# A three-layer interaction network: setup matmuls in pairs of 64 rows, another order of loads, and first rolls straight from x

## The chip, the cores and the metric

The kernel runs on one core of a Trainium2 chip. The metric is the time of one execution in microseconds of device time, lower is better. The profile adds one execution with a record of every instruction; its span runs from the first to the last instruction.

## The reference

```
def _cin_layer(W, b, xk, x0):
    return jnp.einsum('ohm,bhd,bmd->bod', W, xk, x0) + b[None, :, None]
h1 = _cin_layer(W1, b1, x0, x0)
h2 = _cin_layer(W2, b2, h1, x0)
h3 = _cin_layer(W3, b3, h2, x0)
stacked = jnp.concatenate([h1, h2, h3], axis=1)
y = stacked.sum(axis=2) @ W_out + b_out
```

x0 is 512 x 32 x 64 (batch, field, embedding), W1 64x32x32, W2 and W3 64x64x32, `W_out` 192x1. All is fp32.

## The kernel before

**What is computed.** Since the output is one number per batch element, the kernel folds the weights first. v is W3 contracted with W_out's third part, G is W2 contracted with v and W_out's second part. Together with W1 they give quadratic forms of x. Each form is written with squares and products of sums of fields that lie a fixed distance apart ("rolls"), and one set of 128-column weights then turns four tiles of such terms, and a tile of x and x squared, into 128 rows. ACT squares these rows (`uv`), DVE sums them over the embedding, and a few matmuls at the end gather y.

**Accuracy.** The large matmuls run in fp32r. Each operand is split into a rounded part (`_hi`) and the rest (`_lo`), and three of the four products are kept: `w_hi` with `z_hi`, `w_lo` with `z_hi`, `w_hi` with `z_lo`.

**Chunks.** x comes in 8 granules of 128 partitions (32 fields times 4 quads) and 1024 columns. A granule has four chunks, one per quad g, 32 chunks in all. For a chunk SP copies x four times onto 128 partitions (`rep`, four DMAs into `x_rep`), and the four kinds rounded x, rest of x, rounded square, rest of the square from `parts` into `stack` (`stack_kinds`, four DMAs). In the chunk c:

- TensorE: `roll(c+1, CC)` (two fp32r matmuls with the 0/1 matrix `rolls` over `stack` into PSUM `sums`), `lows` (four matmuls over `stack`), tiles CC and AC (six matmuls each), `roll(c+1, DD)`, tiles DD and AD.
- ACT: squares of `sums` (`z_hi`, then in place the full square), the rounded products AC, `uv_out`.
- DVE: products of `sums` and `x_rep` (AC, AD), the rests of the squares (`square_low`), sums of uv and x.
- POOL: rests of the products (`low_of`), rounding of AD (`ad_high`), and in the third and fourth chunk of a granule the rests of a later granule's x and square (`x_low`, `sq_low`).

The order on each engine is written out by hand and each engine works strictly in that order. `roll(n, t)` may overwrite `sums` only when DVE has made the rest of the squares of chunk n-1 (`LO[t]`).

**The start.** SP loads W3 in two halves, x of granule 0, W2, x of granule 1, waits for x, then issues rep and stack of chunk 0, 1, 2, 3 in turn. ACT's queue loads the columns of W_out, W1, `rolls_f` and `turns` (128 KB and 256 KB). On TensorE, L571 makes v: 64 matmuls with 64 rows and 32 columns of weights and one streamed column, the first half of them from W3's first half. (An fp32 matmul shows as two passes.) DVE copies v into `v_w2`. L580 makes G: 32 matmuls of 64 rows and 64 columns with 49 streamed columns, into four PSUM banks. ACT splits x, then copies G bank by bank beside W1 into `rows` (L370 to L377; POOL has put W1 there, L280). DVE builds the 16 symmetric weights `sym` (L484 to L498), TensorE turns them (L590, `turn`), ACT and DVE split the result into `w_hi` and `w_lo` (L384, L388, L501, L505). `turn_late` (L603 to L613) makes the weights of `lows` and `beta` inside chunk 0; in it stand `v_rep`, a repeated v, `w_sq` and `low`. In chunk 0 the order on TensorE is a special one (L657 to L674).

## Time and profile before

| | us |
|---|---|
| median of 3 runs | 267.2 (266.28 to 267.45) |
| the profiled execution's own time | 267.14 |
| its span | 265.3 |
| TensorE (PE) busy | 254.1 (96%) |
| weight loads (PEld) busy | 211.1 (80%) |
| DVE, ACT, POOL busy | 202.1, 216.2, 224.6 |

The page cuts the span into 40 slices; in TensorE's row the first three read 3, 8 and 7 tenths, all from the fourth to the thirty-ninth 9. Engines in the rows: PE is TensorE's matmul, PEld its weight load, DVE VectorE, ACT ScalarE, POOL GpSimd, SPq SyncE's DMA issue. L580 is line 580 of the kernel. A matmul's record is longer than its turn, since matmuls are pipelined; the chain of waits shows the turns.

### The profile page before, as it was taken

What the parts mean: (1) busy time and instruction counts of PE and PEld (TensorE: products, weight loads), DVE (VectorE), ACT (ScalarE), POOL (GpSimd) and SP (SyncE); (2) the same over time, 40 slices, a digit from 0 to 9 for tenths busy, and PEclk for the clock granted to TensorE, in tenths of its full rate; (3) what the DMA queues carried; (4) which work ended last, traced back from release to release, by engine and by line L of the source; (5) the groups of instructions that cost most, each with busy time, mean ns of one, the idle gap of its engine ahead of it and who ended that gap; (6) DMA issues with size and microseconds to landing.
All of it is one profiled execution on the core that took longest, in us unless ns stands there. A gap on an engine that the chain in (4) does not pass through costs nothing.

```text
span 265.3 us, 3964 instructions
## 1 busy us (share of the span) xinstructions
PE 254.1 (96%) x1246; PEld 211.1 (80%) x1246; DVE 202.1 (76%) x211; ACT 216.2 (81%) x238; POOL 224.6 (85%) x125
## 2 busy tenths in 40 slices
PE   3879999999999999999999999999999999999996
PEld 3778677888888888888888888888888888888885
DVE  0034779868887889978887888799887888888892
ACT  2196678998889988998889988998899888887762
POOL 6342589899989999899989998999989998877880
PEclk9999999999999999999999999999999999999999
DMA  5978998887777857685769767685764576700000
GB/s 133 261 175 206 207 228 200 198 193 190 175 161 159 195 124 169 148 189 127 169 147 206 170 148 169 149 190 137 169 150 113 129 178 158 161 0 0 0 2 0
DMA packets 29951, 39.67 MB, mean 150 GB/s; under 512 B 21216, under 2 KB 21360, under 8 KB 29872
## 3 DMA queue, kind: packets, MB, share of 16 engines
q1 hardware_dynamic: 29184, 38.82, 64.0%
q10 hardware_dynamic: 528, 0.66, 0.9%
q8 instruction: 8, 0.13, 0.2%
q0 software_dynamic: 224, 0.01, 0.1%
q14 instruction: 7, 0.06, 0.1%
HBM read 5.91 MB, written 0.00 MB: 22 GB/s over the span
## 4 chain that ended last, share of the span: by engine, by line
PE 91%; DMA 4%; DVE 2%; ACT 2%; SPq 1%; issue 0%; DVEq 0%
PE acc L639 22%; PE acc L635 22%; PE acc L636 21%; PE sums L560 11%; PE acc L629 5%; PE acc L630 5%; DMA x_all<-x 4%; PE acc L580 3%; PE acc L590 1%; SPq L209 1%; DVE uv_sum L546 1%; DVE parts L475 0%; DVE sym L484 0%; ACT parts L323 0%; ACT z_hi L345 0%
## 5 line engine op out<-in xcount | busy, mean ns | idle before, releaser
L276 POOL TENSOR_TENSOR z_lo<-z,z_hi 128x1024 fp32r<-128x1024 f32 x64 | 154.0, 2411 | 23.1 <-ACT z_hi L345 20.5
L465 DVE TENSOR_TENSOR z_lo<-sums,z_hi 128x1024 fp32r<-128x1024 f32 x64 | 78.1, 1220 | 35.2 <-ACT sums L339 34.9
L635 PE MATMUL acc<-z_hi,w_hi 128*128 128x512 f32 x256 | 100.1, 391 | 0.3 <-DVE w_lo L505 0.2
L636 PE MATMUL acc<-z_hi,w_lo 128*128 128x512 f32 x256 | 99.6, 389 | 0.0
L338 ACT ACTIVATE z_hi<-sums 128x1024 fp32r<-128x1024 f32 x62 | 63.7, 1027 | 25.9 <-DVE z L460 25.9
L460 DVE TENSOR_TENSOR z<-sums,x_rep 128x1024 f32<-128x1024 f32 x64 | 77.9, 1217 | 1.8 <-PE sums L560 1.4
L639 PE MATMUL acc<-z_lo,w_hi 128*128 128x512 f32 x256 | 79.1, 389 | 0.0
L339 ACT ACTIVATE sums<-sums 128x1024 f32<-128x1024 f32 x62 | 63.4, 1022 | 0.0
L635 PEld LDWEIGHTS acc<-z_hi,w_hi 128*128 128x128 f32 x256 | 48.2, 188 | 11.1 <-DVE w_lo L505 0.6
L636 PEld LDWEIGHTS acc<-z_hi,w_lo 128*128 128x128 f32 x256 | 48.2, 188 | 9.9
L639 PEld LDWEIGHTS acc<-z_lo,w_hi 128*128 128x128 f32 x256 | 48.0, 188 | 9.9
L560 PE MATMUL sums<-stack,rolls 128*128 128x512 f32 x128 | 40.5, 400 | 0.1
L470 DVE TENSOR_REDUCE uv_sum<-uv 128x1024 f32 (+1 forms) x31 | 37.5, 1209 | 0.0
L351 ACT ACTIVATE uv<-acc,beta 128x1024 f32<-128x1024 f32 x31 | 34.4, 1110 | 0.0
L345 ACT ACTIVATE z_hi<-z 128x1024 fp32r<-128x1024 f32 x32 | 33.6, 1050 | 0.0
L272 POOL CAST z_hi<-z 128x1024 fp32r<-128x1024 f32 x32 | 33.4, 1044 | 0.0
L560 PEld LDWEIGHTS sums<-stack,rolls 128*128 128x128 f32 x128 | 23.9, 192 | 6.2 <-issue 1.2
L629 PE MATMUL acc<-stack,low_hi 128*128 128x512 f32 x64 | 24.9, 389 | 0.0
L630 PE MATMUL acc<-stack,low_lo 128*128 128x512 f32 x64 | 24.9, 389 | 0.0
L259 POOL TENSOR_TENSOR parts<-x_all,parts 128x1024 fp32r<-128x1024 f32 x7 | 16.8, 2406 | 6.3 <-ACT parts L323 6.3
L264 POOL TENSOR_TENSOR parts<-parts 128x1024 fp32r<-128x1024 f32 x7 | 16.9, 2410 | 0.0
L323 ACT ACTIVATE parts<-x_all 128x1024 fp32r<-128x1024 f32 (+1 forms) x8 | 8.4, 1048 | 7.3 <-DMA x_all<-x 7.3
(78 smaller groups left out, 123.0 us busy)
## 6 DMA issues: line engine op xcount, KB each, us to landing
x_rep<-x_all SPq DMA_DIRECT2D x128, 128.0 KB, 2.3
stack<-parts SPq DMA_DIRECT2D x128, 128.0 KB, 2.3
x_all<-x SPq DMA_DIRECT2D x8, 512.0 KB, 4.6
x_all<-W SPq DMA_DIRECT2D x2, 256.0 KB, 5.2
x_all<-W SPq DMA_DIRECT2D x1, 512.0 KB, 11.4
z<-W ACTq DMA_DIRECT2D x1, 256.0 KB, 6.4
turns<-turns_in ACTq DMA_DIRECT2D x1, 256.0 KB, 8.9
rolls_f<-rolls_in ACTq DMA_DIRECT2D x1, 128.0 KB, 6.1
```

Source lines behind the costliest of these rows:

```text
L276: nc.gpsimd.tensor_tensor(z_lo[:, s, t, :], z[:, s, t - AC, :], z_hi[:, s, t, :].bitcast(F32), ALU.subtract).then_inc(LO[t], 1)
L338: nc.scalar.activation(z_hi[:, s, t, :], bank, ACT.Square).then_inc(rounded, 1)
L339: nc.scalar.activation(bank, bank, ACT.Square).then_inc(whole, 1)
L460: nc.vector.tensor_tensor(z[:, s, t - AC, :], flat(sums[:, t - AC, :, :]), x_rep[:, ng, :], ALU.mult).then_inc(ac_done if t == AC else ad_ ...
L465: nc.vector.tensor_tensor(z_lo[:, s, t, :], flat(sums[:, t, :, :]), z_hi[:, s, t, :].bitcast(F32), ALU.subtract).then_inc(LO[t], 1)
L470: nc.vector.tensor_reduce(uv_sum[:, g, bass.ds(G * BJ, BJ)], uv[:, s, :].rearrange("p (j d) -> p j d", d=EMB), AX_X, ALU.add).then_inc(sum ...
L560: mm = nc.tensor.matmul(sums[:, t, h, :], rolls[:, t, :], stack[:, g, h * BANK:(h + 1) * BANK], start=True, stop=True)
L629: nc.tensor.matmul(out(h), low_hi[:], cut, start=start, stop=False)
L630: mm = nc.tensor.matmul(out(h), low_lo[:], cut, start=False, stop=False)
L635: nc.tensor.matmul(out(h), w_hi[:, t, :], cut, start=start, stop=False)
L636: nc.tensor.matmul(out(h), w_lo[:, t, :], cut, start=False, stop=False)
L639: return nc.tensor.matmul(out(h), w_hi[:, t, :], z_lo[:, s, t, h * BANK:(h + 1) * BANK], start=False, stop=t == AD)
```

## The change

- **Setup matmuls.** W3 and W2 lie in SBUF with one half of their columns on partitions 0 to 63 (`up`) and the other on 64 to 127 (`down`). v is made by 32 pairs of matmuls, each 64 rows and 32 columns, one of the pair on each half and each into its own PSUM bank; G by 32 pairs in the same manner (`g_psum` and `g_psum_low`), so with twice as many matmuls of half the width. The pairs of v wait for both halves of W3. DVE and ACT each copy half of v (`v_copied`, `v_copied_low`) and half of G (`g_copied`, `g_copied_low`); POOL makes the repeated rows of G in one copy (`long_g`).
- **Loads.** SP's order is W3, W2 (two halves each), x of granule 0, a wait for it, rep 0, x of granule 1, rep 1, half of `turns`, half of `rolls_f`, rep 2, stack 0, stack 2, rep 3, stack 1, stack 3. ACT's queue loads the two columns of W_out twice, W1, 64 KB of a third roll matrix and 64 KB of `turns`, of which ACT makes the halved copy itself.
- **First rolls.** Chunks 0 and 1 don't wait for `stack`: `first_roll` multiplies unsplit fp32 x from `x_rep` with the third roll matrix, 32 rows for each of the four halves (CC and DD, two of 512 columns each). So chunk 0 needs `stack` only for `lows`. In chunk 1 `lows` stands behind tile DD.
- **Moved work.** POOL instead of ACT and DVE rounds granule 0's x and makes its rests. ACT's work for granule 1 (`x_high`, `square_high`, `square_full`), the rounding of `rolls` and `v_rep` go behind the splitting of the first weights. ACT instead of POOL rounds AD in chunks 0 to 2.

The core of the diff:

```diff
-    rolls = np.concatenate([is_x & sums(col, row, t) for t in (CC, DD)], 1)
+    first = np.where(row < 2 * FIELDS, sums(col, row, CC), sums(col, row, DD))
+    rolls = np.concatenate([is_x & sums(col, row, t) for t in (CC, DD)] + [first], 1)
...
-    turns = np.concatenate([mix, mix / 2, *excess], 1)
+    turns = np.concatenate([mix, *excess], 1)
...
         G_BANKS, G_FIELDS, SPAN = 4, FIELDS // 4, BANK * 4 // FIELDS
-        g_psum = acc[UNITS:P].rearrange("p a (b c) -> p a b c", c=SPAN)
+        g_psum = acc.rearrange("p a (b c) -> p a b c", c=SPAN)
+
+        g_psum_low = sums.rearrange("p a h (b c) -> p (a h) b c", c=SPAN)
+        up, down = slice(0, UNITS), slice(UNITS, P)

...
+            for half, some in enumerate((up, down)):
+                sp.dma_start(w3_sb[some, :], w3_dram[:, half * MM:(half + 1) * MM]).then_inc(w3_in[half], 16)
+            for half, some in enumerate((up, down)):
+                sp.dma_start(w2_sb[some, :], w2_dram[:, half * MM:(half + 1) * MM]).then_inc(w2_in[half], 16)
             load_x(0, x0_in)
-            sp.dma_start(w2_sb, W2.rearrange("o h m -> o (h m)")).then_inc(w2_in, 16)
+            sp.wait_ge(x0_in, 16)
+
+            rep(0, 0)
             load_x(1, x_in)
-            sp.wait_ge(x0_in, 16)
-            for g in range(QUADS):
-                rep(0, g)
-                stack_kinds(0, g, 0)
+            rep(0, 1)
+            sp.dma_start(turns[:, EXCESS_C:, :].rearrange("p t c -> p (t c)"), turns_in[:, P:]).then_inc(excess_in, 16)
+            sp.dma_start(rolls_f[up, 0:2 * P], rolls_in[up, 0:2 * P]).then_inc(rolls_in_sb, 16)
+            rep(0, 2)
+            stack_kinds(0, 0, 0)
+            stack_kinds(0, 2, 0)
+            rep(0, 3)
+            stack_kinds(0, 1, 0)
+            stack_kinds(0, 3, 0)
...
+            pool.wait_ge(x0_in, 16)
+            nc.gpsimd.tensor_copy(parts[:, 0, 0, :].bitcast(F32R), x_cols(0)).then_inc(x0_hi_done, 1)
+            pool.wait_ge(x0_hi_done, 1)
+            nc.gpsimd.tensor_tensor(parts[:, 0, 1, :].bitcast(F32R), x_cols(0), parts[:, 0, 0, :],
+                                    ALU.subtract).then_inc(x_lo_done, 1)

             pool.wait_ge(x_lo_done, 1)
+            pool.wait_ge(g_copied, 2)
+            pool.wait_ge(g_copied_low, 2)
+            nc.gpsimd.tensor_copy(rows[down, FIELDS:WIDE, 0:WIDE], rows[down, 0:HALF, 0:WIDE]).then_inc(long_g, 1)
+            pool.wait_ge(long_g, 1)
+
+            pool.wait_ge(sym_done, 6)
+            sq_low(0, 0)
+            low_of(0, 0, AC)
+            low_of(0, 0, AD)
             x_low(1, 1)
-            pool.wait_ge(sq_lo_done, 1)
-            sq_low(1, 1)
-            low_of(0, 0, AC)
-            ad_high(0, 0, True)
-            low_of(0, 0, AD)

...
-                    ad_high(n, s, first and g == 0)
+                    if not (first and g < 2):
+                        ad_high(n, s)
...
+            act.wait_ge(v_done, 1)
+            for at in (FIELDS, UNITS + FIELDS):
+                some = slice(at, at + FIELDS)
+                nc.scalar.activation(v_w2[some, 0:FIELDS], acc[FIELDS:UNITS, 1, 0:FIELDS], ACT.Copy).then_inc(v_copied_low, 1)
+                nc.scalar.activation(v_w2[some, FIELDS:WIDE], acc[FIELDS:UNITS, 1, 0:HALF], ACT.Copy).then_inc(v_copied_low, 1)
+            act.wait_ge(x0_in, 16)
             square_high(0, 0)
+
+            def q_weights(bank):
+
+                some = slice(UNITS, UNITS + FIELDS)
+                act.wait_ge(g_done, bank + 1)
+                nc.scalar.activation(rows[some, G_FIELDS * bank:G_FIELDS * (bank + 1), 0:WIDE],
+                                     g_psum[some, bank, :, 0:WIDE], ACT.Copy).then_inc(g_copied, 1)
+                nc.scalar.activation(low[some, 0:2, G_FIELDS * bank:G_FIELDS * (bank + 1)],
+                                     g_psum[some, bank, :, WIDE].unsqueeze(1).to_broadcast((FIELDS, 2, G_FIELDS)),
+                                     ACT.Copy).then_inc(linear_done, 1)
...
                                  ).then_inc(low_done, 1)
+            x_high(1, 1)
             act.wait_ge(ad_done, 1)
+            ad_high(0, 0, True)
             nc.scalar.activation(flat(sums[:, DD, :, :]), flat(sums[:, DD, :, :]), ACT.Square).then_inc(dd_full, 1)
+            act.wait_ge(rolls_in_sb, 16)
+            nc.scalar.activation(rolls[up].rearrange("p t c -> p (t c)"), rolls_f[up, 0:2 * P], ACT.Copy).then_inc(rolls_ready, 1)
+            act.wait_ge(v_copied, 4)
+            act.wait_ge(v_copied_low, 4)
+            nc.scalar.activation(v_rep[:], v_w2[up, 0:FIELDS].unsqueeze(1).to_broadcast((UNITS, QUADS, FIELDS)), ACT.Copy
+                                 ).then_inc(v_whole, 1)
+            square_high(1, 1)
...
                         squared(n, s, CC, early)
                         ac_high(n, s, early)
+                    if early:
+                        square_full(1, 1)
+                    if first and g < 2:
+                        ad_high(n, s, early)
...
-                                    ALU.subtract).then_inc(sq_lo_done, 1)
+            for at in (0, UNITS):
+                some = slice(at, at + FIELDS)
+                nc.vector.tensor_copy(v_w2[some, 0:FIELDS], acc[0:FIELDS, 0, 0:FIELDS]).then_inc(v_copied, 1)
+                nc.vector.tensor_copy(v_w2[some, FIELDS:WIDE], acc[0:FIELDS, 0, 0:HALF]).then_inc(v_copied, 1)
+
+            some = slice(UNITS + FIELDS, P)
+            for bank in range(G_BANKS):
+                dve.wait_ge(g_done, bank + 1)
+                nc.vector.tensor_copy(rows[some, G_FIELDS * bank:G_FIELDS * (bank + 1), 0:WIDE],
+                                      g_psum_low[some, bank, :, 0:WIDE]).then_inc(g_copied_low, 1)
+                nc.vector.tensor_copy(low[some, 0:2, G_FIELDS * bank:G_FIELDS * (bank + 1)],
+                                      g_psum_low[some, bank, :, WIDE].unsqueeze(1).to_broadcast((FIELDS, 2, G_FIELDS))
+                                      ).then_inc(linear_done_low, 1)

             def both_orders(to, base, distances):
...
                 pe.wait_ge(w3_in[half], 16)
-                for m in range(FIELDS):
-                    mm = nc.tensor.matmul(acc[some, 0, m:m + 1], w3_v[:, m, some], w3_col[UNITS:P, :], start=True, stop=True)
+
+            for m in range(FIELDS):
+                nc.tensor.matmul(acc[0:FIELDS, 0, m:m + 1], w3_v[up, m, :], w3_col[up, :], start=True, stop=True)
+                mm = nc.tensor.matmul(acc[FIELDS:UNITS, 1, m:m + 1], w3_v[down, m, :], w3_col[down, :], start=True, stop=True)
             mm.then_inc(v_done, 1)

-            pe.wait_ge(w2_in, 16)
-            pe.wait_ge(w2_col_in, 16)
-            pe.wait_ge(v_copied, 2)
...
                 for m in range(G_FIELDS * bank, G_FIELDS * (bank + 1)):
-                    at = (m % G_FIELDS) * SPAN
-                    mm = nc.tensor.matmul(acc[UNITS:P, bank, at:at + WIDE + 1], w2_v[:, m, :], v_w2[:], start=True, stop=True)
+                    at = m % G_FIELDS
+                    nc.tensor.matmul(g_psum[UNITS:UNITS + FIELDS, bank, at, 0:WIDE + 1], w2_v[up, m, :], v_w2[up, :],
+                                     start=True, stop=True)
+                    mm = nc.tensor.matmul(g_psum_low[UNITS + FIELDS:P, bank, at, 0:WIDE + 1], w2_v[down, m, :], v_w2[down, :],
+                                          start=True, stop=True)
                 mm.then_inc(g_done, 1)
...
-            pe.wait_ge(rolls_ready, 1)
-            roll(0, 0, 0, CC, True)
-            roll(0, 0, 0, DD, True)
-
-            pe.wait_ge(consts_in, 16)
+
+            def first_roll(n, t):
+                for h in range(HALVES):
+                    k = HALVES * t + h
+                    some = slice(FIELDS * k, FIELDS * (k + 1))
+                    mm = nc.tensor.matmul(sums[:, t, h, :], rolls_f[some, 2 * P:], x_rep[some, n, h * BANK:(h + 1) * BANK],
+                                          start=True, stop=True)
+                mm.then_inc(c_rolled if t == CC else d_rolled, 1)
+
+            pe.wait_ge(first_rolls_in, 16)
+            pe.wait_ge(rep_in[0], 16 * QUADS)
+            pe.wait_ge(linear_done_low, G_BANKS)
+            pe.wait_ge(g_copied_low, G_BANKS)
+            first_roll(0, CC)
+            first_roll(0, DD)
...
-                        roll(c + 1, N, ng, CC, False)
+                        pe.wait_ge(rep_in[1], 16 * QUADS)
+                        first_roll(1, CC)
                         turn_late()
                         all_rest(AC)
                         all_rounded(AD)
                         all_rest(DD)
-                        roll(c + 1, N, ng, DD, False)
+                        first_roll(1, DD)
                         pe.wait_ge(low_ready, 1)
+                        pe.wait_ge(stack_in[0], 16 * KINDS)
                         lows(False)
...
                         all_rest(AD)
                         continue
+                    late = first and g == 1
+                    if late:
+                        pe.wait_ge(rolls_zero, 1)
+                        pe.wait_ge(rolls_ready, 1)
                     if not final:
                         roll(c + 1, N, ng, CC, False)
-                    if not (first and g < 2):
-                        pe.wait_ge(uv_ready, c - 1)
-                    lows(True)
-                    tile(CC)
+                    if late:
+                        all_rounded(CC, True)
+                        all_rest(CC)
+                    else:
+                        if not (first and g < 2):
+                            pe.wait_ge(uv_ready, c - 1)
+                        lows(True)
+                        tile(CC)
                     tile(AC)
                     if not final:
                         roll(c + 1, N, ng, DD, False)
                     tile(DD)
+                    if late:
+                        pe.wait_ge(stack_in[1], 16 * KINDS)
+                        lows(False)
                     if final:
```

## Rows read from the trace of the kernel before

**Rows 1.** Windows: stretch, its us, busy us of each engine, TensorE's granted clock, DMA share, GB/s

```profile
0.00:10.00 10.00, 5.36 (x96) 5.39 (x97) 0.11 (x1) 1.54 (x2) 5.65 (x14) 1.00 0.81 200
100.00:200.00 100.00, 100.00 (x443) 82.51 (x442) 84.99 (x84) 89.69 (x94) 95.39 (x49) 1.00 0.71 162
```

**Rows 2.** Chain of waits, 0 to 45 us: start, duration, what

```profile
2.28 10.28 DMA x_all<-x
...
15.21 7.31 PE acc L580 x64
...
22.55 0.49 ACT x_all L370
...
23.14 1.09 DVE sym L484 x2
...
25.31 1.66 PE acc L590 x6
...
26.99 0.49 ACT w_hi L388
...
31.07 0.46 PE sums L560 x2
31.54 0.31 PE acc L608 x2
...
32.49 0.22 PE acc L612 x2
```

**Rows 3.** DMA view, 0 to 40 us: GB/s by slice of 1 us; issues, KB, us to landing

```profile
GB/s 0 0 160 179 193 217 234 285 359 370 180 131 236 204 143 85 201 209 188 229 201 213 205 197 201 209 221 197 213 201 201 205 193 225 197 166 272 368 221 123
...
x_rep<-x_all SPq DMA_DIRECT2D x20, 128.0 KB, 2.4
```

**Rows 4.** View of line 209, the two loads of W3

```profile
L209 SPq DMA_DIRECT2D x_all<-W x2: 629/714/799, 0.8 to 1.4; - x2
...
DMA to landing us min/median/max: 3.8/5.2/6.7
```

**Rows 5.** Instructions by line and form, 0 to 45 us: busy us, mean ns; idle before

```profile
L276 POOL TENSOR_TENSOR z_lo<-z,z_hi 128x1024 fp32r<-128x1024 f32 x5 | 12.0, 2408 | 9.1 <-ACT z_hi L345 8.9
L571 PE MATMUL acc<-w_col,x_all 64*32 64x1 f32 x128 | 7.3, 192 | 4.6 <-DMA x_all<-W 4.6
...
L272 POOL CAST z_hi<-z 128x1024 fp32r<-128x1024 f32 x3 | 3.1, 1042 | 0.0
...
L280 POOL COPY x_all<-z 64x1024 f32<-64x1024 f32 x1 | 1.0, 1031 | 3.3 <-DMA z<-W 3.3
```

**Rows 6.** Timeline of ACT: start, duration, line, what, count [idle before, releaser]

```profile
15.43 0.40 ACT L360 ACTIVATE rolls<-rolls_f 128x256 fp32r<-128x256 f32 x1
15.74 0.29 ACT L362 ACTIVATE v_rep<-v_w 64x128 f32<-64x128 f32 x1
15.98 1.06 ACT L323 ACTIVATE parts<-x_all 128x1024 fp32r<-128x1024 f32 x1
16.94 1.04 ACT L326 ACTIVATE parts<-x_all 128x1024 fp32r<-128x1024 f32 x1
...
30.82 1.01 ACT L403 ACTIVATE sums<-sums 128x1024 f32<-128x1024 f32 x1 [0.91 <-DVE z L460]
...
37.71 1.03 ACT L338 ACTIVATE z_hi<-sums 128x1024 fp32r<-128x1024 f32 x1 [1.45 <-DVE z L460]
...
43.93 1.03 ACT L338 ACTIVATE z_hi<-sums 128x1024 fp32r<-128x1024 f32 x1 [0.44 <-DVE z L460]
```

**Rows 7.** Timeline of SP's DMA issues, same columns

```profile
19.00 2.49 SPq L196 DMA_DIRECT2D x_rep<-x_all  x4
```

**Rows 8.** Timeline of DVE, 43 to 48 us

```profile
43.81 1.21 DVE L470 TENSOR_REDUCE uv_sum<-uv 128x16 f32<-128x1024 f32 x1
...
46.40 1.22 DVE L465 TENSOR_TENSOR z_lo<-sums,z_hi 128x1024 fp32r<-128x1024 f32 x1
```

**Rows 9.** Timeline of TensorE at 48 us: the roll of chunk 3's DD

```profile
48.41 0.62 PE L560 MATMUL sums<-stack,rolls 128*128 128x512 f32 x2
```

More of the change, by code:

```diff
@@ L265, in sq_low, with ad_high @@
                                         ALU.subtract).then_inc(sq_lo_done, 1)
-            def ad_high(n, s, first):
+            def ad_high(n, s):
                 pool.wait_ge(ad_done, n + 1)
-                if not first:
-                    pool.wait_ge(used[AD], n - 1)
+                pool.wait_ge(used[AD], n - 1)
                 pool.nop(nofuse=True)
@@ L302, in granule @@
                     low_of(n, s, AC)
-                    ad_high(n, s, first and g == 0)
+                    if not (first and g < 2):
+                        ad_high(n, s)
                     low_of(n, s, AD)
+                    if first and g == 0:
+                        sq_low(1, 1)
                     if g >= 2 and ahead:
@@ L311, in _, with ad_high @@
         def _(act):
-            act.dma_start(w3_col[UNITS:P, :], W_out[2 * UNITS:3 * UNITS, :]).then_inc(w3_col_in, 16)
-            act.dma_start(v_w2[:, WIDE:WIDE + 1], W_out[UNITS:2 * UNITS, :]).then_inc(w2_col_in, 16)
+            for some in (up, down):
+                act.dma_start(w3_col[some, :], W_out[2 * UNITS:3 * UNITS, :]).then_inc(w3_col_in, 16)
             act.dma_start(w1_sb.rearrange("p r c -> p (r c)"), W1.rearrange("o h m -> o (h m)")).then_inc(w1_in, 16)
-            act.dma_start(rolls_f[:], rolls_in).then_inc(rolls_in_sb, 16)
-            act.dma_start(turns[:].rearrange("p t c -> p (t c)"), turns_in).then_inc(consts_in, 16)
+            for some in (up, down):
+                act.dma_start(v_w2[some, WIDE:WIDE + 1], W_out[UNITS:2 * UNITS, :]).then_inc(w2_col_in, 16)
+            act.dma_start(rolls_f[:, 2 * P:], rolls_in[:, 2 * P:]).then_inc(first_rolls_in, 16)
+            act.dma_start(turns[:, MIX, :], turns_in[:, 0:P]).then_inc(mix_in, 16)
+            def ad_high(n, s, first):
+                act.wait_ge(ad_done, n + 1)
+                if not first:
+                    act.wait_ge(used[AD], n - 1)
+                nc.scalar.activation(z_hi[:, s, AD, :], z[:, s, 1, :], ACT.Copy).then_inc(ad_hi, 1)
             def x_high(G, slot):
-                if isinstance(G, int) and G == 0:
-                    act.wait_ge(x0_in, 16)
-                else:
-                    act.wait_ge(x_in, 16 * G)
+                act.wait_ge(x_in, 16 * G)
                 nc.scalar.activation(parts[:, slot, 0, :].bitcast(F32R), x_cols(G), ACT.Copy).then_inc(x_hi_done, 1)
@@ L355, in _ @@
             nc.scalar.activation(low[0:UNITS, 2:4, :], low[0:UNITS, 0:2, :], ACT.Square).then_inc(table_in, 1)
-            x_high(0, 0)
-            square_high(0, 0)
-            square_full(0, 0)
-            act.wait_ge(rolls_in_sb, 16)
-            nc.scalar.activation(rolls[:].rearrange("p t c -> p (t c)"), rolls_f[:], ACT.Copy).then_inc(rolls_ready, 1)
-            act.wait_ge(v_copied, 2)
-            nc.scalar.activation(v_rep[:], v_w2[:, 0:FIELDS].unsqueeze(1).to_broadcast((UNITS, QUADS, FIELDS)), ACT.Copy
-                                 ).then_inc(v_whole, 1)
@@ L364, in _ @@
-            x_high(1, 1)
-            square_high(1, 1)
-            square_full(1, 1)
-            for bank in range(G_BANKS):
-                act.wait_ge(g_done, bank + 1)
-                nc.scalar.activation(rows[UNITS:P, G_FIELDS * bank:G_FIELDS * (bank + 1), 0:WIDE],
-                                     g_psum[:, bank, :, 0:WIDE], ACT.Copy).then_inc(g_copied, 1)
-                nc.scalar.activation(low[UNITS:P, 0:2, G_FIELDS * bank:G_FIELDS * (bank + 1)],
-                                     g_psum[:, bank, :, WIDE].unsqueeze(1).to_broadcast((UNITS, 2, G_FIELDS)),
-                                     ACT.Copy).then_inc(linear_done, 1)
-                if G_FIELDS * bank < HALF:
-                    nc.scalar.activation(rows[UNITS:P, FIELDS + G_FIELDS * bank:FIELDS + G_FIELDS * (bank + 1), 0:WIDE],
-                                         g_psum[:, bank, :, 0:WIDE], ACT.Copy).then_inc(g_copied, 1)
+            act.wait_ge(mix_in, 16)
@@ new lines, in _ @@
+            nc.scalar.activation(turns[:, MIX_HALF, :], turns[:, MIX, :], ACT.Copy, scale=0.5).then_inc(half_ready, 1)
+            act.wait_ge(v_done, 1)
[3 more added lines that the diff above has]
+                nc.scalar.activation(v_w2[some, FIELDS:WIDE], acc[FIELDS:UNITS, 1, 0:HALF], ACT.Copy).then_inc(v_copied_low, 1)
@@ L572, in _ @@
             mm.then_inc(v_done, 1)
[L574 to L576 removed]
+            pe.wait_ge(w2_col_in, 32)
+            pe.wait_ge(v_copied, 4)
+            pe.wait_ge(v_copied_low, 4)
+            for half in range(2):
+                pe.wait_ge(w2_in[half], 16)
             for bank in range(G_BANKS):
                 for m in range(G_FIELDS * bank, G_FIELDS * (bank + 1)):
[L579 to L581 removed]
@@ L603, in turn_late @@
             def turn_late():
+                pe.wait_ge(excess_in, 16)
                 pe.wait_ge(sq_copied, 2)
```

51 lines of the change are left out of this document (27 added, 24 removed).

## The prediction

> **What bounds the kernel now.** I read the page's busy shares first and then the windows view, to see when TensorE is busy: from 100 to 200 us for all 100 us, in the first 10 us for half of them [rows 1]. So the steady part is fixed by TensorE's own work, 32 chunks of 32 matmuls, about 7.25 us a chunk, of which the change touches only the rolls of two chunks. Only the start can give anything, and a lead won there counts only if no other engine takes it back before the steady part.
>
> The chain of waits shows the start [rows 2]. The x of granule 0 lands at 12.56. ACT rounds it, DVE makes its low part, and because DVE works in order, its copies of v into `v_w2` stand behind that: the 64 passes of L580 start at 15.21, though the passes that make v (L571) had ended near 12. L580 runs to 22.5; then come ACT's last copy of G (22.55), DVE's building of `sym` (from 23.14), the turns (L590, to 26.97), and ACT's copy of three turned weights at 26.99. I call that copy's start T0; it is my yardstick, for behind it ACT, DVE and TensorE go through the same list in both kernels, with insertions.
>
> **The change, part by part.** The sum is made on the profiled execution: span 265.3, own time 267.14, which is 0.06 under the median of the runs, 267.2. The 1.8 us around the span stay.
>
> *x of granule 0.* It now goes out behind W2 as well as W3. In the slices of 1 us of the DMA view [rows 3] those from 2 to 9 add up to 2.0 MB; x's last bytes fall about there, and it counted as landed at 12.56, 2.5 us later. What now stands ahead of x's end is 1.97 MB: W3, W2 and x with 0.52 each, W1 0.26, and 0.13 of constants on ACT's queue (0.39 before). At the old rates x lands at 12.5. But the slices of 359 and 370 had two full queues, and ACT's is emptier now: with 220 GB/s, about slices 5, 6 and 12, the 1.44 MB left at 5 us last until 11.5, and with 2 to 2.5 for landing X is 13.5 to 14.0. I take X = 13.1, between them, and keep 12.2 to 14.5. The x of granule 1 goes out behind the first rep; it is used at 24, which hides it.
>
> *v and G.* W3's second half landed 6.7 us after its issue at 1.4 [rows 4], at 8.1; the pairs need both halves, so v starts there instead of at 4.6. An L571 pass (64 rows, 32 columns of weights) takes 7.34/128 = 57.3 ns [rows 5], an L580 pass (64 columns) 7.31/64 = 114 ns [rows 2]: twice the columns, twice the time. G's passes become 32 columns wide and twice as many. No row shows two passes in different row halves at once. Bounds for a pair: 57.3 ns, side by side (no lower, since one pass alone takes that), and 114.6, in turn. I take the lower, since the two use different rows, columns and PSUM banks, and keep both. v is 64 pairs of passes, 3.7 us, to 11.8; DVE and ACT copy it beside each other, four small copies each, 0.5 (ACT's larger v_rep took 0.24 until the next instruction began [rows 6]); G takes another 3.7, to 16.2 with a few waits; its last copies end at 16.7.
>
> The Trainium skill (TensorEngine Tiling (Array Packing), Key Properties) says that different tiles can load weights and multiply in parallel; the same page, under Instruction Overhead, says that a matmul of one column lasts as long as one of 60, and not to take tiling from a dimension that is small already. By the first the sum stays as it is; by the second v, with its one column, gains nothing and the time is that of rival 1 below. No run here shows either yet.
>
> *What now starts `sym`.* POOL gets x's rounding, x's low part and the new copy `long_g` in a row: a cast of 1.04, a subtraction of 2.41, and 64x768 copied at the pace of 1.03 for 64x1024, 0.8 [rows 5]. With waits that is X + 4.4 = 17.5. ACT has two squares, 0.96 from one to the next [rows 6], and four copies of 0.49 as at 22.55 [rows 2]: X + 3.9. So POOL ends last: `sym` starts at 17.5 instead of 23.14, and G's 16.7 has 0.8 to spare.
>
> *First rolls.* rep(0,0) needs 2.5 us for four issues [rows 7], the last at X + 1.9, and lands 2.4 later [rows 3]: X + 4.3. An fp32 matmul with 128 columns takes 0.22 (L612, two passes), so 0.88 with 512, against 0.23 for one matmul of the old roll (L560, two in 0.46) [rows 2]. For a roll of two halves that is 0.46 as before at best, 0.88 side by side, 1.76 in turn; I take 0.88, as for v and G. Both rolls end at X + 6.1, the first turn at X + 6.5, `sym` is whole 2.15 after its start (23.14 to 25.31) at X + 6.55, and 1.68 later, as from L590's start to 26.99, T0 is X + 8.28 = 21.4. Before it was 26.99: **5.6 us earlier**.
>
> *What ACT gives back.* Before, ACT did x_high, square_high and square_full of granule 1, the rolls' rounding and v_rep ahead of T0. All now stand behind it, and ad_high of chunks 0 to 2 comes over from POOL. ACT's squares and copies of 1024 columns follow each other in 0.95. From the old rows [rows 6], in us from T0:
> - x_high(1,1) fills the old gap ahead of DD's square (3.83). ad_high(0) puts 0.95 before it, then come the rolls' copy and v_rep: v_whole at 6.3. turn_late waits for it on TensorE, with all that is queued behind it there, and starts at 6.35 instead of 4.5 (L608 [rows 2]); low_hi, beta and ACT's loop are 1.87 late.
> - Chunk 1: ad_high(1) stands between product AD and DD's square. square_full(1,1) lies in a wait. DD's square starts at 13.55; it was 10.72 (37.71). Its low part on DVE ends at 16.75 and lets roll(2,DD) go: TensorE stands still there for some 2 us.
> - Chunk 2: CC's squares at 15.42 and 16.35, DVE's low part and product AD to 19.77, ad_high(2) at 19.8, uv_out 20.75, DD at 21.8 instead of 16.94 (43.93). DVE has sum_uv, sum_x and the next product ahead of DD's low part, 2.6 us from 43.81 to 46.40 [rows 8]; they can begin when uv is out, at 21.85. So DD's low part ends at 25.8, before at 20.63 (47.62).
> - roll(3,DD) then starts at 25.87. Before it stood at 48.41 [rows 9], which is 21.42. TensorE itself is ready at 25.55.
>
> So 4.45 of the 5.6 are given back. Behind this ACT and DVE are 0.4 ahead of before, TensorE 1.16, and before they had 0.8 of slack there (47.62 against 48.41), so nothing stops TensorE again. In one formula: X + 8.28 + 25.87 - 48.41 = X - 14.26 = -1.16 us, and 267.14 - 1.16 = **266.0 us**.
>
> *Costed at nothing.* SP's first round of reps and stacks ends near 37; stack(1,0) is in by 46 and needed at 50. stack(0,0) lands at 28 to 30 and is needed at 32, stack 1 at 37 and needed at 40. Without this cover each late microsecond costs one. POOL loses three casts (3.1) and gains sq_low(0,0) ahead of its first low part; each of its results is ready over 1 us before its use. The doubled column loads are four-byte rows beside megabytes. The halving of MIX lies in ACT's idle time before 12.
>
> **The rivals.**
> 1. *Pairs of passes overlap only in part* (slower). With p ns a pair, G is ready at 9.4 + 0.128 p and passes POOL's 17.5 from p = 63; from p = 72 the change loses. At 86, halfway, or with v in turn and G side by side, `sym` starts at 20.4, T0 is 24.3, and the time 268.9. For it: L571 streams one column and still needs 57 ns, so its time is loading or issuing, which need not double up. Against: other rows, other banks.
> 2. *They don't overlap at all* (slower). `sym` starts at 24.1, T0 is 28.0, the same insertions follow: +5.4, 272.5 us; with the rolls in turn too, 274.2. A lower granted clock in the setup would look alike; against that it is 1.00 in the first 10 us too, behind 4.6 us without a matmul [rows 1].
> 3. *The rolls of four times 32 rows run in turn.* They end at X + 7.8, T0 moves by 1.6: 267.6 us. The rolls of chunk 1 hide in the waits above.
> 4. *Less is given back* (faster). x lands at 12.2, or one of the three waits on ACT's list is shorter than I make it: -2 to -3.3, 264 to 265. For it: the waits stand in series on three engines, and I let each end as late as the rows allow. Against: ACT's added 5 us are all on rows.
>
> **How the numbers follow.** Chances: forecast 0.50, rival 1 0.17, rival 2 0.08, rival 3 0.10, rival 4 0.15. The forecast alone spans 264.9 to 267.4, by X. A measurement of this kernel can tell about 0.5%, 1.3 us, from no change: faster is under 265.9, slower over 268.5. Faster: 0.22 of the forecast and 0.14 of rival 4, 0.36. Same: 0.28 of the forecast, 0.05 of rival 1, 0.08 of rival 3, 0.41. Slower: the rest, 0.23. The range 264.2 to 269.8 leaves out the best of rival 4, all of rival 2 and the worst of rival 1, under 0.2 together.
>
> **What would show it.** Right: the passes of v start near 8 and last 3.7 us, G's 3.7; `sym` starts near 17.5, right behind POOL's `long_g`; ACT's copy of three weights stands near 21.4; TensorE waits in chunk 0 for v_rep and in chunk 1 for DVE's low part of DD. Wrong: G's copies ending after `long_g`; x landing outside 12.2 to 14.5; TensorE without a gap between 26 and 40, which would mean a gain of 3 us or more; a granted clock under 1 before 20 us.

## The result: 1.3% slower

| | before | after |
|---|---|---|
| median of 4 runs on one chip, us | 266.7 (266.3 to 267.5) | 270.0 (268.9 to 270.3) |
| ratio to before, 95% interval | | 1.013 (1.010 to 1.016) |
| profiled execution: own time, span | 267.14, 265.3 | 270.3, 268.4 |
| T0, ACT's copy of three turned weights [rows 2] | 26.99 | 23.47 |
| roll(3,DD) on TensorE [rows 9] | 48.41 | 50.86 |
| from there to the end of the span | 216.9 | 217.5 |

The forecast was 266.0 us with a range to 269.8, so the sign was wrong and the range just missed. The lead at T0 is 3.5 us instead of the 5.6 forecast. Up to roll(3,DD) 6.0 us are given back instead of 4.45, and 0.65 more are lost behind it: -3.52 + 5.97 + 0.65 = +3.10, the difference of the spans.

The windows view of after, in the columns of [rows 1]. The steady part is as before, TensorE busy for all 100 us. New is a fall of the granted clock behind 30 us to 0.50, TensorE's lower level (1.2 GHz):

```profile
0.00:10.00 10.00, 3.17 (x112) 3.20 (x114) 0.38 (x2) 1.54 (x2) 4.74 (x12) 1.00 0.69 156
20.00:30.00 10.00, 7.38 (x34) 4.04 (x34) 7.39 (x13) 8.29 (x14) 5.96 (x3) 1.00 0.83 196
30.00:32.00 2.00, 1.58 (x11) 1.59 (x12) 1.32 (x2) 1.15 (x3) 2.00 (x2) 0.92 0.95 217
32.00:34.00 2.00, 2.00 (x6) 1.52 (x6) 0.29 (x1) 1.97 (x4) 1.49 (x1) 0.50 0.90 207
34.00:36.00 2.00, 2.00 (x8) 0.82 (x6) 1.23 (x1) 2.00 (x3) 0.69 (x1) 0.73 0.88 203
36.00:40.00 4.00, 4.00 (x18) 3.11 (x17) 2.77 (x3) 2.54 (x4) 2.91 (x2) 1.00 1.04 250
...
100.00:200.00 100.00, 100.00 (x443) 82.57 (x442) 84.24 (x83) 88.98 (x93) 95.33 (x49) 1.00 0.71 163
```

The 1.00 of the first row is not a measured full level. The trace of after holds a record of the granted clock only from 18.01 on, the trace of before only from 26.93 on, each beginning with the full level, and the view prints 1.00 where there is no record. The instructions tell more. The turns are the same eight passes in all versions; their durations in ns (shortest, median, longest) in before, in after and in the run e3 below, whose record reads 0.50 from 18.16 to 24.98:

```profile
L590 PE MATMUL acc<-turns,sym x8: 415/421/579, 24.3 to 26.5; 128*128 128x128 f32 x8
L669 PE MATMUL acc<-turns,sym x8: 275/275/377, 21.4 to 23.0; 128*128 128x128 f32 x8
L669 PE MATMUL acc<-turns,sym x8: 421/421/582, 20.6 to 22.2; 128*128 128x128 f32 x8
```

So before still ran its turns at the lower level, just ahead of T0. In after G began at the lower level too: the passes of one member of the pairs start every 0.08 us up to 17.9, and every 0.06 us from the moment at which the record begins:

```profile
17.75 0.28 PE L644 MATMUL acc<-v_w,x_all 64*32 64x49 f32 x1
...
17.83 0.28 PE L644 MATMUL acc<-v_w,x_all 64*32 64x49 f32 x1
...
18.15 0.22 PE L644 MATMUL acc<-v_w,x_all 64*32 64x49 f32 x1
...
18.21 0.22 PE L644 MATMUL acc<-v_w,x_all 64*32 64x49 f32 x1
```

The chain of waits of after, the counterpart of [rows 2]:

```profile
1.45 5.25 DMA x_all<-W
6.83 0.19 PE acc L632
...
14.50 0.26 PE acc L644
19.41 0.56 DVE x_all L536
...
20.33 1.14 PE sums L655 x6
...
29.97 0.21 ACT v_rep L448
...
30.42 0.35 PE acc L688 x2
...
31.93 0.85 PE acc L719 x2
32.78 0.43 PE acc L715
```

The last two lines show the fall of the clock: 0.85 for a pair and 0.43 for one matmul, which at full clock take 0.46 [rows 2] and half of that. ACT's timeline names what held G up and what is late behind T0:

```profile
4.59 2.31 ACTq L350 DMA_DIRECT2D turns<-turns_in  x1
...
13.43 0.31 ACT L394 ACTIVATE turns<-turns 128x128 f32<-128x128 f32 x1 [4.95 <-DMA turns<-turns_in]
13.76 0.19 ACT L398 ACTIVATE v_w<-acc 32x32 f32<-32x32 f32 x1
...
23.47 0.51 ACT L425 ACTIVATE w_hi<-acc 128x384 fp32r<-128x384 f32 x1
...
29.87 0.29 ACT L448 ACTIVATE v_rep<-v_w 64x128 f32<-64x128 f32 x1
```

TensorE had v whole near 10.6, and DVE copied its half at once (10.66). ACT's half of v stood behind the halving of MIX, for which ACT waited until `turns` landed at 13.4. So G started at 14.50. TensorE's own timeline shows the stops that follow:

```profile
30.42 0.35 PE L688 MATMUL acc<-cols,v_rep 64*128 64x1 f32 x2 [1.51 <-ACT v_rep L448]
...
41.94 0.70 PE L621 MATMUL sums<-stack,rolls 128*128 128x512 f32 x2 [0.84 <-DVE z_lo L516]
...
50.86 0.70 PE L621 MATMUL sums<-stack,rolls 128*128 128x512 f32 x2
...
65.92 0.70 PE L621 MATMUL sums<-stack,rolls 128*128 128x512 f32 x2 [0.29 <-DVE z_lo L516]
```

### The profile page after: what moved, and what is told of

Its sections match the earlier page's. It is cut to its first block, busy times and chain, and to the rows that moved or that the text cites. A ratio compares the mean times of both kernels' runs of the same rounds, so it can differ in the third digit from the quotient of the medians.

```text
span 268.4 us, 4134 instructions
## 1 busy us (share of the span) xinstructions
PE 250.1 (93%) x1318; PEld 203.9 (76%) x1318; DVE 203.2 (76%) x220; ACT 218.0 (81%) x243; POOL 228.0 (85%) x126
## 4 chain that ended last, share of the span: by engine, by line
PE 80%; ACT 5%; issue 4%; DVE 3%; SPq 3%; DMA 3%; POOL 2%; DVEq 0%; ACTq 0%
PE acc L719 19%; PE acc L716 19%; PE acc L715 19%; PE sums L621 9%; PE acc L710 5%; PE acc L709 5%; SPq L204 2%; DMA x_all<-W 2%; DVE z L511 2%; SPq L215 1%; PE acc L644 1%; POOL z_lo L296 1%; POOL parts L285 1%; PE acc L632 1%; PE sums L655 1%
## 5 line engine op out<-in xcount | busy, mean ns | idle before, releaser
L296 POOL TENSOR_TENSOR z_lo<-z,z_hi 128x1024 fp32r<-128x1024 f32 x64 | 153.8, 2406 | 21.7 <-ACT z_hi L382 18.1
L719 PE MATMUL acc<-z_lo,w_hi 128*128 128x512 f32 x256 | 79.9, 393 | 0.0
L621 PE MATMUL sums<-stack,rolls 128*128 128x512 f32 x120 | 37.3, 392 | 1.1 <-DVE z_lo L516 1.1
L292 POOL CAST z_hi<-z 128x1024 fp32r<-128x1024 f32 x29 | 30.2, 1042 | 0.0
L621 PEld LDWEIGHTS sums<-stack,rolls 128*128 128x128 f32 x120 | 22.0, 188 | 7.1 <-issue 2.7
L285 POOL TENSOR_TENSOR parts<-parts 128x1024 fp32r<-128x1024 f32 x8 | 19.3, 2411 | 3.5 <-DVE sym L559 3.5
L709 PEld LDWEIGHTS acc<-stack,low_hi 128*128 128x128 f32 x64 | 12.0, 188 | 3.9 <-issue 0.8
```

Source lines behind the costliest of these rows:

```text
L296: nc.gpsimd.tensor_tensor(z_lo[:, s, t, :], z[:, s, t - AC, :], z_hi[:, s, t, :].bitcast(F32), ALU.subtract).then_inc(LO[t], 1)
L621: mm = nc.tensor.matmul(sums[:, t, h, :], rolls[:, t, :], stack[:, g, h * BANK:(h + 1) * BANK], start=True, stop=True)
L709: nc.tensor.matmul(out(h), low_hi[:], cut, start=start, stop=False)
L719: return nc.tensor.matmul(out(h), w_hi[:, t, :], z_lo[:, s, t, h * BANK:(h + 1) * BANK], start=False, stop=t == AD)
```

## The experiments

Theory A: three separate losses: ACT's wait for MIX ahead of G; the stop for `v_rep` and the low clock behind it; the casts of AD on ACT. Rival B: the setup holds a stretch at the low clock in any order, which eats what is won ahead of it. ("Stretch" here and below is one at 0.50 behind the first clock record.) Rival C: loads or POOL's low parts hold chunks 1 to 3, not ACT's list. Each ratio is to before on the same chip. The moments at which the first loads land differ by up to 2.4 us between the profiled executions (v starts, behind W3, at 6.6 to 9.0), so I compare lists from T0, and whole times by the ratios.

**e1, `v_rep` early.** ACT copies `v_rep` before its copies of G.

```diff
             square_full(0, 0)
+            act.wait_ge(v_copied, 4)
+            act.wait_ge(v_copied_low, 4)
+            nc.scalar.activation(v_rep[:], ...).then_inc(v_whole, 1)
             for bank in range(G_BANKS):
```

> v_rep moves on ACT from behind T0 to a place ahead of the copies of G; nothing else changes. Theory A (the wait for v_rep stops TensorE and the stop brings the clock down): turn_late starts at 28.9 instead of 30.42, the granted clock stays 1.00 through 36, product AD of chunk 1 starts at 34.4 instead of 36.39, and the time falls by 2.0, to 268.0. Rival B (ACT's list is the bound, TensorE's stop costs nothing by itself): ACT's low_hi comes 1.1 earlier and the time falls by at most 1.1, to 268.9. Rival C (the clock falls in any case since TensorE is thinly used from 20 us on): the granted clock still shows 0.50 for some 4 us and the time is 269.0 or more.

1.0073 (1.0043 to 1.0104), 268.0 us. The stop at `turn_late` is gone, and roll(3,DD) stands 24.97 behind T0 instead of 27.39. But the low clock is not gone: it now lies before T0. The windows of e1:

```profile
20.00:24.00 4.00, 2.78 (x17) 1.86 (x17) 3.40 (x10) 2.47 (x5) 1.15 (x1) 0.88 0.80 196
24.00:26.00 2.00, 2.00 (x7) 1.57 (x6) 1.42 (x3) 1.76 (x4) 1.23 (x1) 0.50 0.87 201
26.00:28.00 2.00, 2.00 (x9) 1.61 (x9) 2.00 (x2) 2.00 (x5) 1.29 (x1) 0.89 0.86 199
```

**e2, filler.** Twelve matmuls that nobody reads, in the stop before `turn_late`.

```diff
                         first_roll(1, CC)
+                        pe.wait_ge(sq_copied, 2)
+                        for _ in range(12):
+                            nc.tensor.matmul(acc[:, 3, 2 * P:], w_hi[:, CC, :], z_hi[:, 0, CC, 0:2 * P], start=True, stop=True)
                         turn_late()
```

> Twelve extra matmuls of 256 columns into a PSUM area that is written afresh afterwards stand on TensorE ahead of turn_late, so that it works through the wait for v_rep instead of idling; the wait itself stays. Theory A: the granted clock stays 1.00 until 36, the 1.6 us that the matmuls from 31.6 to 36.3 lose come back, product AD of chunk 1 starts at 35.5 instead of 36.39, bound by DVE, and the time falls by 0.9, to 269.1. Rival C (the clock falls in any case): granted clock 0.50 as before, time 270.0 or a little more.

1.0114 (1.0045 to 1.0182): not told apart from after. In the profile the clock stays at 1.00 once its record has begun (17.46), and roll(3,DD) stands 26.44 behind T0, 0.95 less than in after, though TensorE in after lost about 1.6 us to the clock: the stop before roll(2,DD), which waits for DVE's low part, grew from 0.84 to 1.38.

**e3, MIX late.** ACT waits for `turns` behind square_full.

```diff
-            act.wait_ge(mix_in, 16)
-            nc.scalar.activation(turns[:, MIX_HALF, :], ...).then_inc(half_ready, 1)
             act.wait_ge(v_done, 1)
...
             square_full(0, 0)
+            act.wait_ge(mix_in, 16)
+            nc.scalar.activation(turns[:, MIX_HALF, :], ...).then_inc(half_ready, 1)
```

> ACT's wait for the 64 KB of turns and its halving move from ahead of its copies of v to behind square_full of granule 0. Theory A: ACT's copies of v come at 10.7 instead of 13.76, G starts at 11.4 instead of 14.5, sym starts at 17.3 (POOL's copy then ends last) instead of 20.19, T0 moves from 23.47 to 20.6, and since ACT's list is in series behind T0, the time falls by 2.9, to 267.1. Rival D (the start is covered by the loads and the wait moves): G starts no earlier than 13.5 because W2 or the column of W_out lands late, the time falls by under 1. Rival B2 (a lead won ahead of T0 is given back again behind it): T0 at 20.6, yet the time stays above 269.

1.0096 (1.0068 to 1.0124); the interval overlaps with that of after (1.010 to 1.016), so a gain in time is not shown. G starts at 11.34, and `sym` starts at 17.43 behind POOL's `long_g`, where the prediction had put it (17.5). TensorE then stood still for 2.4 us until x_rep landed, and ran at 0.50 from 18.2 to 25.0. DVE's and TensorE's rows of e3:

```profile
17.43 1.08 DVE L543 TENSOR_TENSOR sym<-x_all 128x256 f32<-128x256 f32 x2 [0.55 <-POOL x_all L316]
```

```profile
18.57 2.09 PE L655 MATMUL sums<-x_rep,rolls_f 32*128 32x512 f32 x8 [2.39 <-DMA x_rep<-x_all]
```

The first rolls took 2.09 instead of 1.14 us, and T0 was 22.7. Part of the gain went into the clock, as B says.

**e4, pairs taken apart.** All passes on one half of the rows come first, then those on the other (for v whole, for G bank by bank).

```diff
             for m in range(FIELDS):
                 nc.tensor.matmul(acc[0:FIELDS, 0, m:m + 1], w3_v[up, m, :], ...)
+            for m in range(FIELDS):
                 mm = nc.tensor.matmul(acc[FIELDS:UNITS, 1, m:m + 1], w3_v[down, m, :], ...)
```

> The same matmuls of v and G in another order: all of one row half first and then all of the other (for G bank by bank), so neighbours no longer alternate between the row halves. Theory A (it is the alternation that makes two passes overlap): v takes 7.3 instead of 3.7, G 7 or more instead of 4.9, T0 is 4 to 6 us later, time 274 to 276. Rival E (the short passes would come at this pace anyway, since each is only 32 columns wide): v 3.7 as now and the time 270.

1.034 (1.027 to 1.041), T0 at 28.79. So neighbours in different row halves do overlap, and taking them apart costs some 5 us here. v took 7.2 us and G 8.4. Part of the loss is the clock: its record begins at 29.0 in e4, so the turns ran at the lower level (421 ns), and from `sym` to T0 it took 4.28 us instead of 3.28. G's first 13 passes, in turn on one row half, show the price of one pass alone at that level, about 80 ns from start to start:

```profile
15.25 1.24 PE L645 MATMUL acc<-v_w,x_all 64*32 64x49 f32 x13 [0.78 <-DVE v_w L531]
```

**e5, e1 and e3 together.** **e6, AD back on POOL**, alone. **e7, all three.** e6's edit:

```diff
@@ gpsimd
             low_of(0, 0, AC)
+            ad_high(0, 0, True)
             low_of(0, 0, AD)
...
-                    if not (first and g < 2):
-                        ad_high(n, s)
+                    ad_high(n, s, first and g == 0)
@@ scalar
-            ad_high(0, 0, True)
...
-                    if first and g < 2:
-                        ad_high(n, s, early)
```

> Both earlier edits together: ACT waits for the mixing matrix only behind square_full, and copies v_rep before the copies of G. Theory A (three separate losses: ACT's wait for the matrix ahead of G, the stop of TensorE for v_rep with the lower clock behind it, ACT's casts of AD in chunks 0 to 2): the two gains add in part. sym starts at 17.5, T0 at 22.7 as with the first edit alone, no stop at turn_late, roll(3,DD) at T0 + 25.3 = 48.0; time 267.5. Rival B (the setup always holds a stretch at 1.2 GHz, which eats what is gained before it): no better than the better of the two, 268.0 to 268.5.

> Only the rounding of AD in chunks 0 to 2 goes back from ACT to POOL. Theory A: v_rep is ready 0.95 us earlier, TensorE's stop before turn_late is 0.6 instead of 1.5 us and the clock stays at 2.4 GHz behind it (1.6 us), and the waits for DVE's low parts at 42 and 66 us go: 267.3, ratio about 1.005. Rival C (what holds chunks 1 to 3 is the loads of x_rep and stack, or POOL's low parts, not ACT's list): the stop shrinks, the end moves by less than 1 us, 269.3.

> All three: v_rep early, wait for the mixing matrix late, rounding of AD on POOL. Theory A: T0 at 22.7, from there to roll(3,DD) TensorE's own work alone, some 23.7 us, so 46.4 against 48.41 before, time 265 (ratio 0.995). Rival B: 267 to 267.5. Rival C: as the run with the first two edits, 267.5.

e5: 1.0027 (1.0006 to 1.0049), T0 21.7, roll(3,DD) at T0 + 25.27. e6: 0.996 (0.993 to 0.999), roll(3,DD) at T0 + 23.44. e7: 0.993 (0.990 to 0.996), T0 21.59, roll(3,DD) at T0 + 23.20. One undo, e6, turns the loss into a gain, and goes beyond what I expected of it (ratio 1.005). The gains do not add up: against after's 1.013, e5 wins 1.0%, e6 1.7%, both together (e7) 2.0%. So the three losses are not as separate as A has them. TensorE's rows of e6, against the stops of after:

```profile
28.98 0.35 PE L686 MATMUL acc<-cols,v_rep 64*128 64x1 f32 x2 [0.38 <-ACT v_rep L448]
...
38.54 0.70 PE L619 MATMUL sums<-stack,rolls 128*128 128x512 f32 x2 [0.43 <-DVE z_lo L514]
...
46.82 0.61 PE L619 MATMUL sums<-stack,rolls 128*128 128x512 f32 x2
```

From roll(3,DD) to the end of its span there are 216.8 us, as before. Rival C falls: with the same loads and three casts more on POOL the stops shrank.

**e8, e7 and a filler ahead of the first rolls**; **e12, the same again.**

```diff
+            for _ in range(2):
+                nc.tensor.matmul(acc[0:FIELDS, 1, :], w2_v[up, 0, :], w2_sb[up, 0:BANK], start=True, stop=True)
             pe.wait_ge(first_rolls_in, 16)
             pe.wait_ge(rep_in[0], 16 * QUADS)
```

> The same three, and two filler matmuls of 512 streamed fp32 columns (32 weight columns, into PSUM that nobody reads) between G and the first rolls, where TensorE waited 2.4 us for x_rep. Theory A: the granted clock stays 1.00 through the setup, the first rolls take 1.14 instead of 2.09 us, T0 is 21.7, time 264 (ratio 0.991). Rival B (the clock falls at the next stop instead): as without the filler, 265. If the filler itself delays the rolls, x_rep is not what they wait for, and the time is up to 1 us longer than without.

> The kernel with all three edits and the filler ahead of the first rolls once more, in more rounds, as the fastest version so far. If the clock of the setup is worth what the lower stretch cost before (1 us or more), the ratio to before is 0.987 to 0.991; if the filler only moves the wait, it is as without it, 0.993.

e8: 0.989 (0.984 to 0.994); e12: 0.989 (0.985 to 0.992), 263.6 us, the fastest version here. T0 was 23.82 in e8, whose W3 landed at 9.0, and 22.14 in e12, not the 21.7 expected. In e12 the clock's record begins at 15.42, and its windows show 1.00 through the rest of the setup:

```profile
16.00:20.00 4.00, 3.51 (x45) 1.42 (x41) 3.35 (x10) 1.32 (x6) 1.25 (x3) 1.00 0.92 208
20.00:24.00 4.00, 3.10 (x19) 2.23 (x16) 2.01 (x4) 3.66 (x6) 2.36 (x1) 1.00 0.84 201
24.00:30.00 6.00, 5.66 (x29) 3.67 (x27) 4.62 (x5) 5.50 (x11) 5.04 (x3) 1.00 0.89 204
```

Whether the filler adds to e7 the intervals (0.990 to 0.996 and 0.985 to 0.992) don't settle.

**e9, the price of a pair.** In e7, between G and the first rolls:

```diff
+            for streamed in (1, 25, 49, 97):
+                for m in range(8):
+                    nc.tensor.matmul(acc[0:FIELDS, 1, 0:streamed], w2_v[up, m, :], w2_sb[up, 0:streamed], ...)
+                    nc.tensor.matmul(acc[FIELDS:UNITS, 0, 0:streamed], w2_v[down, m, :], w2_sb[down, 0:streamed], ...)
```

> The kernel with all three edits, and between G and the first rolls, where TensorE waited 1.8 us for x_rep, 32 more pairs of matmuls of the same 64 rows and 32 columns into PSUM that nobody reads: 8 pairs each with 1, 25, 49 and 97 streamed columns. Theory A: a pair takes the longer of the weight loads (57 ns, as v's pairs) and the streaming of one member, and fp32 streams at 0.22 us for 128 columns: 57, 57, 82 and 162 ns. Rival: the two weight loads wait for each other wherever more than one column is streamed, 81 ns or more from 25 columns on, and 97 columns in little more than that. Time: the pairs take 2.9 us and hold the rolls up by about 1 us, but keep the clock at 1.00, 264 to 265.

1.0005 (0.997 to 1.004), slower than expected: each matmul is two passes, which I had forgotten, so the pairs took 4.3 us. From the first of the 16 pairs of passes to the last (15 intervals) it was 0.87 us with 1 streamed column, 0.85 with 25, 0.87 with 49, 1.26 with 97: 57 to 58 ns a pair up to 49 columns, 84 with 97. As written, neither side had that. With the two passes counted, Theory A's rule gives 57, 57, 57 and 83 (0.22 us for two passes of 128 columns, L612 in [rows 2]), which is what came out. G's own pairs, with the same shape as the third group, run at 81 ns at first and at 57 at the end, in this kernel as in after. TensorE's timeline of e9, early in G and then in the third group:

```profile
11.84 0.28 PE L642 MATMUL acc<-v_w,x_all 64*32 64x49 f32 x1
11.88 0.28 PE L644 MATMUL sums<-v_w,x_all 64*32 64x49 f32 x1
11.92 0.28 PE L642 MATMUL acc<-v_w,x_all 64*32 64x49 f32 x1
```

```profile
18.13 0.22 PE L659 MATMUL acc<-x_all 64*32 64x49 f32 x1
18.14 0.22 PE L660 MATMUL acc<-x_all 64*32 64x49 f32 x1
18.19 0.22 PE L659 MATMUL acc<-x_all 64*32 64x49 f32 x1
```

The clock's level goes with the 81. In each version with pairs G's pairs take 81 to 82 ns up to the first clock record and 57 behind it (17.46 in e2, 14.74 in e3, 15.71 in e7, 15.15 in e9, 15.09 in e10, 15.42 in e12); in e1, e5, e6 and e8 the record begins as G ends or later, and all of G runs at 81. In e4 one pass alone takes as much at the lower level. So G's pairs overlap whole as v's do, and the 81 is the price of one pass at the lower level.

**e10, x_rep from DRAM.** In e7, x_rep of chunk 0 is loaded from DRAM right behind x, POOL copies `long_g` before the rest of x, and one filler stands behind the first rolls.

```diff
             load_x(0, x0_in)
+            for k in range(QUADS):
+                sp.dma_start(x_rep[FIELDS * k:FIELDS * (k + 1), 0, :]..., x_dram[bass.ds(0, 1)]...[0:FIELDS]).then_inc(rep_in[0], 16)
             sp.wait_ge(x0_in, 16)
-            rep(0, 0)
```

> The kernel with all three edits; besides, x_rep of chunk 0 is loaded from DRAM right behind x instead of from x's landed copy, POOL copies long_g ahead of the rest of x, and one filler matmul of 512 streamed columns stands behind the first rolls. Theory A: the first rolls no longer wait for x_rep, sym starts at G's last copy, 17.0, T0 is 20.9 instead of 21.6, and the clock stays at 1.00: 263. Rival: 0.5 MB more among the first loads delays W2 or x by up to 2 us, and G, the stacks or x_rep of chunk 1 with it: 264.5 to 266.

1.0016 (0.999 to 1.004): the expectation of 263 missed, and so did the reason of the rival, since x landed at 12.5. The first rolls did come earlier (17.42), but POOL's moved work now lay beside DVE's building of `sym`, which took 2.86 instead of 1.09. DVE's and POOL's rows:

```profile
17.28 2.86 DVE L542 TENSOR_TENSOR sym<-x_all 128x256 f32<-128x256 f32 x2
```

```profile
16.86 2.33 POOL L317 TENSOR_TENSOR parts<-x_all,parts 128x1024 fp32r<-128x1024 f32 x1
```

T0 was 22.27, later than in e7, and the clock fell to 0.50 from 21.9 to 25.3 in spite of the filler. One such run does not tell what of the time is POOL's place and what the clock.

**e11, one part alone in the kernel before:** ACT instead of POOL rounds AD in chunks 0 to 2, the reverse of e6's edit.

> The kernel before with one part of the change alone: ACT instead of POOL rounds AD in chunks 0 to 2. Theory A (ACT's list behind T0 is what chunks 1 to 3 wait for, so a cast put between product AD and DD's square delays DVE's low part and the next roll by itself): three casts of 0.95, less the 0.8 that TensorE had in hand at roll(3,DD), and 0.6 behind it: roll(3,DD) near 50.5 instead of 48.4, time 2 to 3 us longer, ratio 1.008 to 1.011. Rival C (ACT had waits of 0.91, 1.45 and 0.44 us there that take the casts; in the changed kernel they cost time only because of the work of granule 1 and the stop before them): ratio 0.998 to 1.003.

1.0085 (1.0054 to 1.0116), at the full level from T0 on (the record begins at 26.08). roll(3,DD) stands 23.92 behind T0 instead of 21.42, and 0.7 more is lost behind it: 3.2 us in the profiles for one moved kind of cast, lessened in the span (267.6) by a T0 0.9 earlier. The medians say 2.3 us (1.4 to 3.1). TensorE's rows of e11:

```profile
41.10 0.70 PE L569 MATMUL sums<-stack,rolls 128*128 128x512 f32 x2 [0.95 <-DVE z_lo L474]
...
46.09 0.50 PE L638 MATMUL acc<-stack,low_hi 128*128 128x512 f32 x1 [1.12 <-ACT uv L357]
...
50.03 0.70 PE L569 MATMUL sums<-stack,rolls 128*128 128x512 f32 x2
```

## Why the prediction was wrong

**The yardstick held, three steps did not.** By the formula, with x's measured landing of 12.93, the span should have changed by 12.93 - 14.26 = -1.33. It changed by +3.1. The 4.4 between them are 2.26 at T0, 1.52 from T0 to roll(3,DD) and 0.65 behind it.

1. *T0: G's start, and its price.* "The halving of MIX lies in ACT's idle time before 12" failed: `turns` came in at 13.4, and ACT's copies of v, and G, stood behind that wait. G started 2.1 late, though v was whole 1.2 early. Its pairs then took 4.85 us in all instead of 3.7. Here the forecast halved the price of a pass with its width, from 114 to 57 ns; at the lower level, at which TensorE ran until 18.0, such a pass takes 81 even alone (e4). So `sym` was 2.7 late, at 20.19, set by G's copies and not by POOL. Behind `sym` 0.6 came back: the forecast took the turns at 1.68 from before, where they ran at the lower level, and in after they ran at the full one. T0 then stood right behind ACT's two casts of the first rolls, which had taken 1.14 us for the eight passes instead of 1.76: all four row groups ran side by side. The wait is the part that counts: in e3, without it but with most of G at 81 ns, `sym` started at 17.43, as forecast. That G's price stayed hidden there is in part luck, since W3 was whole at 6.6 instead of 8.1. By rival 1's formula, with 57 for v and 76 on average for G, G would be ready at 17.9, 0.4 behind POOL. The edit had been costed at nothing without asking when its DMA lands.
2. *Behind T0: the list and the clock.* `turn_late` stood at T0 + 6.95 instead of the 6.35 forecast, since ACT's list up to `v_rep` took longer (DD's square at T0 + 5.16 instead of 4.78); e2 has the same (6.98). That is 0.6 of the 1.52. The other 0.95 is the clock. The sum took 2.4 GHz for granted. It held against a lower clock that the view reads 1.00 in the first 10 us of before, where nothing is recorded, and named one as a sign against it only before 20 us. The stop at `v_rep` (1.51) was foreseen and priced as a stop; behind it the clock fell for 3.4 us (31.66 to 35.08), and TensorE lost about 1.6 us more (the excess of the slow matmuls over 0.23 and 0.46). e2, in which the clock stayed up, had roll(3,DD) 0.95 earlier from T0: the rest vanished in the wait for DVE's low part.
3. *"Nothing stops TensorE again."* ACT's and DVE's lead behind roll(3,DD) was too short: 0.29 of waiting at 65.92 and some short ones, 0.65 together. e11 shows the same loss, with a wait at 65.09, without the rest of the change, and e6 shows it gone with AD back on POOL.

**The stretches.** Every profiled execution of the changed kernel without a filler or e9's pairs ahead of its first rolls or of `turn_late` had such a stretch, each at another place (23 to 26 in e1, 18.2 to 25 in e3, 36 to 43 in e4, 20 to 23 in e5, 22 to 25 in e6 and e10, 19 to 23 in e7), and those with one had none (e2, e8, e9, e12). So B is right that an edit without a filler moves it, and wrong that it comes in any order and eats all: e5 to e7 gained on after with it. Not every execution has one: by the mean clock of the span 4 of 10 in e1, 3 of 10 in e3, 2 of 10 in e5, 4 of 10 in e6 and 2 of 6 in e7 had no fall behind the first record. In e1 these were faster (267.2 to 267.6 against 267.4 to 269.0), in e5 to e7 no gain is seen. So the price of a stretch is shown for after, by e2's profile, and not in general. Which stop brings it on is not settled.

Two sums slip without weight: 6.55 + 1.68 is 8.23 and not 8.28, and x at 12.2 gives 265.1 and not 264.9.

**What was right.** x landed at 12.93 (13.1 forecast). The pairs of v overlap: 3.8 us for 64 pairs of passes, 57 ns a pair, the price of one pass in [rows 5]. The Trainium skill's two sentences (TensorEngine Tiling (Array Packing), Key Properties and Instruction Overhead) are decided for the first: even with one streamed column per matmul, the second tile came for nothing. The list behind T0 was nearly right in size: 25.87 us forecast, 26.44 in e2 with the clock up. And the list is what mattered: AD's three casts, which the sum had on ACT's list, cost 2.3 us by the medians (e11), while the change without them wins 1.1 (e6: 0.4% of 266.1).

**The rivals.** Rival 1 gave nearly the right time and `sym` (268.9 and 20.4) for the wrong reason: v's and G's pairs overlap whole, and what made `sym` late was ACT's wait. Rivals 2 and 3 are out by e4 and by the 1.14 us of the rolls, though the lower clock that rival 2 set aside was there. Rival 4 did not occur. None of them held a wait on ACT ahead of G.

## What to carry over

A lead in the setup is worth what the slowest engine's list leaves of it: count each instruction that moves onto that list between two results that another engine waits for, and try that move by itself, as e11 did. Before an added edit is costed at nothing, ask when its operand lands and what stands behind it on its engine. Price a new stop of TensorE once as a stop and once more as a stretch at the lower clock. Before a price is carried from one place of a trace to another, check that both ran at the same level, by one instruction that both have: a clock of 1.00 ahead of the first clock record says nothing.
